# Values of two units from one 512-column product, in a cross-attention kernel on one core

### What is the reference?

```python
# x: 64 x 512; ctx: 6272 x 512; 32 query heads, 8 key/value heads of 128
h = layernorm(x)
q = rope(h @ wq); k = rope(ctx @ wk); v = ctx @ wv        # k and v: 8 heads, 4 query heads share one
o = softmax(q @ k.T / sqrt(128) + mask) @ v
x = x + o @ wo
x = x + gelu(layernorm(x) @ ((w1 @ w2.T) * sparse_mask) + b2)
x = x + mix(layernorm(x))                                  # small 4 x 4 Sinkhorn mixing of four streams
```

### What does the change do?

From the second block on, one product of 512 columns gives the values of two units (four heads) for one key tile; the first block keeps products of 256 columns for one unit. A plan made when the program is built gives each product its slot, its PSUM bank and the places in SBUF (14 places of a key tile and two heads, where there were seven) that have come free. Tiles 3 to 6 of a pair are made in the pair's first unit, tiles 0 to 2 one unit earlier; for the first pair of a block that is the last unit of the block before. In the middle blocks the third unit's last product stands in its second slot, and the last unit's last key product in the last unit's first slot. The raw context gets four places instead of seven, and its splitting starts a slot earlier. The sparse-mix products of the last block spread over both slots of its last unit. The output weights go in nine parts instead of seven.

```diff
+def plan_values():
+    work, seat, count = [[] for _ in range(UNITS * NB)], {}, {}
...
+    def quad(b, q, tiles):
+        b0, g0 = (b, 0) if q else (b - 1, 2)
+        before = [seat[b0, g0 + k, t] for k in range(2) for t in range(KT)]
+        for t in tiles:
+            u = UNITS * b + 2 * q - (1 if t < EARLY_V else 0)
+            piece(u, t if t < EARLY_V else t - EARLY_V, b, [t], [2 * q, 2 * q + 1], sorted(before[2 * t:2 * t + 2]))
+
+    for u in range(UNITS * NB):
+        b, g = u // UNITS, u % UNITS
+        if b == 0:
+            for i in range(4):
+                tiles = list(range(2 * i, min(2 * i + 2, KT)))
+                piece(u, i, 0, tiles, [g], [(KT if g == UNITS - 1 else 0) + t for t in tiles])
+        elif g in (0, 2):
+            quad(b, g // 2, range(EARLY_V, KT))
+        elif g == 1:
+            quad(b, 1, range(EARLY_V))
+        if g == UNITS - 1 and b < NB - 1:
+            quad(b + 1, 0, range(EARLY_V))
...
-        WO_FIRST = [0, 4, 7, 11, 18, 25, 29, 32]
+        WO_FIRST = [0, 4, 7, 11, 15, 18, 22, 25, 29, 32]
...
-        def pe_project_v(pe, b, g, i):
+        def pe_project_v(pe, u, k):
...
+            n = p.units * 2 * DH
+            w = slice(p.unit * 2 * DH, (p.unit + p.units) * 2 * DH)
+            for j, t in enumerate(p.tiles):
                 for c in range(DC):
...
+                    last = split_matmul(p_kv[p.bank][:, j * n:(j + 1) * n], ct_hi[:, c, keys], ct_lo[:, c, keys],
                                         wv_hi[:, c, w], wv_lo[:, c, w], c == 0, c == DC - 1)
...
         def pe_slot(pe, b, g, s, prev=True, last=False):
...
             pe_scores(pe, b, g, s, 0)
...
+            if s == 0 and last and g == UNITS - 1:
+                pe_mix(pe, 0)
+                pe_scores(pe, b, g, s, 1)
+                pe_pv(pe, h - 1, 0)
+                pe_mix(pe, 1)
+                pe_pv(pe, h - 1, 1)
+            elif s == 0 and middle and g == UNITS - 1:
+                pe_project_k(pe, b, g, 3)
+                pe_scores(pe, b, g, s, 1)
+                pe_pv(pe, h - 1, 0)
+                pe_pv(pe, h - 1, 1)
+                for k in values:
+                    pe_project_v(pe, u, k)
+            elif s == 0:
+                if middle and g == UNITS - 2:
+                    values.pop()
+                pe_project_v(pe, u, values.pop(0))
...
+                pe_scores(pe, b, g, s, 1)
...
+            else:
+                nb, ng = (b, g + 1) if g < UNITS - 1 else (b + 1, 0)
+                pe_project_k(pe, nb, ng, 0)
+                queries()
+                pe_scores(pe, b, g, s, 1)
+                pe_project_k(pe, nb, ng, 1)
+                pe_pv(pe, h - 1, 0)
+                if middle and g == UNITS - 2:
+                    pe_project_v(pe, u, values[-1])
+                pe_project_k(pe, nb, ng, 2)
+                pe_pv(pe, h - 1, 1)
+                if not (middle and g == UNITS - 2):
+                    pe_project_k(pe, nb, ng, 3)
...
         def act_slot(b, g, s, prev=True, last=False):
...
+                if s == 0 and g == UNITS - 1:
+                    if start:
+                        values(0)
+                    elif not last:
+                        split_ctx(2, 3)
+                    act_exp(act, b, g, s, 1)
+                    act_plane(act, b, g, s, 1)
...
+                        act_pt(act, h, 0)
+                        values(0, 1)
+                        split_ctx(4, 5)
+                        values(2)
```

More of the change, by code:

```diff
@@ L8 @@
+from collections import namedtuple
 from contextlib import ExitStack
+from itertools import combinations
 import concourse.bass as bass
@@ L33 @@
 QC = HQ // HKV * TOK
-VPIECES = 4
+MIXES = 4
 SCALE = float(DH) ** -0.5
@@ L55, in key_piece, with piece, v_pieces, v_in_bank @@
     return slice(KEY_AT[i % 2], KEY_AT[i % 2 + 1])
-def v_tiles(p):
-    return range(2 * p, min(2 * p + 2, KT))
 PT_TILES = (range(0, 4), range(4, KT))
+VPLACES = 2 * KT
+EARLY_V = 3
+Piece = namedtuple("Piece", "n bank block tiles unit units at step free")
+def plan_values():
+    work, seat, count = [[] for _ in range(UNITS * NB)], {}, {}
+    read_by = [0] * VPLACES
+    done = [0]
+    def piece(u, bank, block, tiles, units, places):
+        done[0] += 1
+        free = max(read_by[n] for n in places)
+        step = places[1] - places[0] if len(places) > 1 else 1
+        work[u].append(Piece(done[0], bank, block, tiles, units[0], len(units), places[0], step, free))
+        for k, n in enumerate(places):
+            t, g = tiles[k // len(units)], units[k % len(units)]
+            seat[block, g, t] = n
+            count[block, g, t] = done[0]
+            read_by[n] = 2 * (2 * (UNITS * block + g) + 1) + (1 if t in PT_TILES[0] else 2)
+    def quad(b, q, tiles):
[16 more added lines that the diff above has]
+            quad(b + 1, 0, range(EARLY_V))
+    return work, seat, count
+V_WORK, V_SEAT, V_COUNT = plan_values()
+def v_pieces(u):
+    return max(p.n for w in V_WORK[:u + 1] for p in w)
+def v_in_bank(u, bank):
+    return max((p.n for w in V_WORK[:u + 1] for p in w if p.bank == bank), default=0)
 LIFT = 32768.0
@@ L149, in perceiver, with raw_of @@
         acc = place("acc", [P, HKV, QC], F32, R_ACC)
-        ctx_raw = place("ctx_raw", [P, KT, DC, P], F32, R_RAW)
-        STAGE_AT = [R_V, R_V + 4096, R_V + 8192, R_PT, R_PT + 4096, R_PT + 8192, R_RAW, R_RAW + 4096, R_RAW + 8192]
+        ctx_raw = place("ctx_raw", [P, 4, DC, P], F32, R_RAW)
+        R_V2 = R_V + 2048 * KT
+        ctx_first = place("ctx_first", [P, KT - 3, DC, P], F32, R_V2)
+        def raw_of(b, t):
+            return ctx_first[:, t - 3, :, :] if b == 0 and t >= 3 else ctx_raw[:, t % 4, :, :]
+        STAGE_AT = [R_V, R_V + 4096, R_V + 8192, R_PT, R_PT + 4096, R_PT + 8192, R_V2, R_V2 + 4096, R_V2 + 8192]
         stage = [place(f"stage{i}", [P, DC, SC], F32, a) for i, a in enumerate(STAGE_AT)]
@@ L164, in both @@
             return place(name, shape, F32, where), place(name + "_lo", shape, F32R, where)
-        WO_FIRST = [0, 4, 7, 11, 18, 25, 29, 32]
+        WO_FIRST = [0, 4, 7, 11, 15, 18, 22, 25, 29, 32]
         WO_PARTS = len(WO_FIRST) - 1
-        wo_early = both("wo_early", [P, 7, D], R_RAW)
+        spare = sorted(V_SEAT[NB - 1, 2, t] for t in range(KT))
+        wo_at = next(c for c in combinations(spare, 3) if c[1] - c[0] == c[2] - c[1])
+        spare = [n for n in spare if n not in wo_at]
+        wo_wv0 = both("wo_wv0", [P, DC, 2, D], R_WV_LO)
+        wo_early = both("wo_early", [P, 3, D], R_RAW)
         wo_wv = both("wo_wv", [P, DC, 2, D], R_WV_HI)
@@ L196, in perceiver @@
         rc = place("rc", [P, 2, BK], F32, R_KT + 4 * 2 * BK)
-        rq = sb("rq", [P, QC])
-        rqs = sb("rqs", [P, QC])
+        rq = place("rq", [P, QC], F32, R_RAW + 3 * 2048)
+        rqs = place("rqs", [P, QC], F32, R_RAW + 3 * 2048 + 1024)
         ident = sb("ident", [P, P])
@@ L373, in load_ctx @@
         def load_ctx(queue, b, t):
-            need(queue, ctx_hi_ready, KT * (b - 1) + t + 1)
-            need(queue, ctx_lo_ready, KT * (b - 1) + t + 1)
-            queue.dma_start(ctx_raw[:, t, :, :],
+            if b == 1 and t == 3:
+                queue.wait_ge(q_lo_ready, HKV)
+            elif b > 0:
+                before = KT * b + t - 4 if t >= 4 else t if b == 1 else KT * (b - 1) + (t + 4 if t < 3 else 3)
+                queue.wait_ge(ctx_hi_ready, before + 1)
+                queue.wait_ge(ctx_lo_ready, before + 1)
+            queue.dma_start(raw_of(b, t),
                          A["ctxT"][:, bass.ds(b * BK + t * P, P)].rearrange("(c p) n -> p c n", p=P)
@@ L453, in _ @@
                         load_stage(3 * (h + 3) + r)
+                if h == HKV - 1:
+                    load_mask(1)
+                turn_probs(h, 0)
                 if h == HKV - 2:
                     load_rope(1)
[L456 to L459, removed]
+                turn_probs(h, 1)
                 row_of_factors(h)
@@ L462, in _ @@
                 if h == HKV - 3:
[L463 to L466, removed]
+                    for t in range(4):
+                        load_ctx(sp, 1, t)
+                if h == HKV - 2:
+                    for t in range(4, KT):
                         load_ctx(sp, 1, t)
@@ L644, in pe_slot @@
             h = 2 * u + s
[L645 to L656, removed]
-            pe_scores(pe, b, g, s, 0)
@@ L659, in pe_slot @@
[L659 to L674, removed]
+            values = list(range(len(V_WORK[u])))
@@ new lines, in pe_slot, with queries @@
+            middle = 0 < b < NB - 1
+            def queries():
+                if b == 0 and h + 2 < HKV:
+                    pe_project_q(pe, h + 2)
+            pe_scores(pe, b, g, s, 0)
+            if s == 0 and last and g == UNITS - 1:
[17 more added lines that the diff above has]
+                pe_scores(pe, b, g, s, 1)
+                if prev:
+                    pe_pv(pe, h - 1, 0)
+                pe_project_v(pe, u, values.pop(0))
+                if prev:
```

(214 more changed lines are left out.)

189 lines of the change are left out of this document (107 added, 82 removed).

### Where does the old version spend its time?

One profiled execution on the slowest core, in us unless ns is written; L12 is line 12 of the kernel. 1 busy time (PEld: TensorE's weight loads), 2 busy tenths in 40 slices (PEclk: granted clock), 3 DMA queues, 4 the chain that ended last, 5 costly groups with the idle time before them and its releaser, 6 DMA issues. The chain is left out here.

```text
span 988.4 us, 16999 instructions
## 1 busy us (share of the span) xinstructions
PE 917.9 (93%) x6065; PEld 857.0 (87%) x6065; DVE 739.9 (75%) x1463; ACT 561.3 (57%) x891; POOL 425.1 (43%) x372
## 2 busy tenths in 40 slices
PE   6999999999999999999999999999999999998500
PEld 5999999999999999999999999999999999967300
DVE  6576779766887668777686777866779767867787
ACT  2365556666676567566576566666567566564200
POOL 3574564334554434554434554434554436700000
PEclk9999999999999999999999999999999999999655
DMA  9568658565556546655556544756645766592000
GB/s 287 142 140 178 126 98 162 107 101 86 119 86 99 114 69 112 102 109 96 85 89 119 107 99 66 123 95 114 97 97 88 129 133 114 82 271 89 1 0 6
DMA packets 272708, 107.14 MB, mean 108 GB/s; under 512 B 219248, under 2 KB 264048, under 8 KB 272624
## 3 DMA queue, kind: packets, MB, share of 16 engines
q1 hardware_dynamic: 270512, 105.01, 55.0%
q10 hardware_dynamic: 2112, 1.05, 0.4%
HBM read 54.45 MB, written 0.19 MB: 55 GB/s over the span
## 5 line engine op out<-in xcount | busy, mean ns | idle before, releaser
L1033 POOL TENSOR_TENSOR rc<-rc,rs 128x512 f32<-128x512 f32 x112 | 157.0, 1402 | 377.4 <-DVE rs L1157 377.4
L535 PE MATMUL p_kv<-wv_hi,ct_hi 128*128 128x256 f32 x784 | 221.7, 283 | 1.2 <-POOL wv_lo L1015 1.2
L537 PE MATMUL p_kv<-wv_hi,ct_lo 128*128 128x256 f32 x784 | 221.7, 283 | 0.0
L536 PE MATMUL p_kv<-wv_lo,ct_hi 128*128 128x256 f32 x784 | 221.7, 283 | 0.0
L1173 DVE SCALAR_TENSOR_TENSOR planes<-scores,planes 128x896 f16<-128x896 f32 x112 | 136.9, 1223 | 77.3 <-ACT planes L846 75.6
L1189 DVE CUSTOM_DVE_ANT_0 scores<-p_s,mask_sb,n_run 128x896 f32<-128x896 f32 x112 | 128.6, 1148 | 50.9 <-PE p_s L537 49.8
L536 PE MATMUL p_kv<-ct_lo,wk_hi 128*128 128x384 f32 (+1 forms) x440 | 160.1, 364 | 0.0
L535 PE MATMUL p_kv<-ct_hi,wk_hi 128*128 128x384 f32 (+1 forms) x440 | 160.0, 364 | 0.0
L537 PE MATMUL p_kv<-ct_hi,wk_lo 128*128 128x384 f32 (+1 forms) x440 | 159.9, 363 | 0.0
L535 PEld LDWEIGHTS p_kv<-wv_hi,ct_hi 128*128 128x128 f32 x784 | 150.2, 192 | 1.5 <-issue 1.5
L537 PEld LDWEIGHTS p_kv<-wv_hi,ct_lo 128*128 128x128 f32 x784 | 150.2, 192 | 0.0
(11 more groups left out here) (191 smaller groups left out, 1706.6 us busy)
## 6 DMA issues: line engine op xcount, KB each, us to landing
ctx_raw<-in_ctxT SPq DMA_DIRECT2D x45, 256.0 KB, 6.2
stage<-in_wq SPq DMA_DIRECT2D x16, 512.0 KB, 7.0
fac_all<-fac_row SPq DMA_DIRECT2D x55, 128.0 KB, 4.1
turned<-planes SPq DMA_TRANSPOSE x224, 3.0
cos_sb<-in_cosT SPq DMA_DIRECT2D x7, 448.0 KB, 3.6
sin_sb<-in_sinT SPq DMA_DIRECT2D x7, 448.0 KB, 5.8
mask_sb<-in_mask SPq DMA_DIRECT2D x14, 224.0 KB, 3.6
stage<-in_wk SPq DMA_DIRECT2D x4, 512.0 KB, 5.7
```

Of the source, the lines that this page charges most:

```text
L535: nc.tensor.matmul(out, w_hi, x_hi, start=start, stop=False)
L536: nc.tensor.matmul(out, w_hi, x_lo, start=False, stop=False)
L537: return nc.tensor.matmul(out, w_lo, x_hi, start=False, stop=stop)
L1033: nc.gpsimd.tensor_tensor(rc[:, i // 2, f], rc[:, i // 2, f], rs[:, i // 2, f], ALU.add).then_inc(k_rotated, 1)
```

### How long did it take before?

| | |
|---|---|
| time, median of 3 runs (lowest to highest) | 991.53 us (990.53 to 991.76) |
| profiled execution: its own time, its span | 990.23 us, 988.4 us |
| TensorE busy, matmuls | 917.9 us, 93% of the span |
| VectorE busy | 739.9 us, 75% |
| ScalarE busy | 561.3 us, 57% |
| GpSimd busy | 425.1 us, 43% |
| mean granted TensorE clock | 0.966 |

### What was predicted before the run?

TensorE was taken to set the pace, counted from one matmul's start to the next. From 991.5 us, 9.3 us less for wide products and 2.5 us back for losses gave about 984.7 us, between 980.5 and 990.

### Faster or slower?

New time over old: 1.005, so close to no change.

| | before | after |
|---|---|---|
| time, median of 5 runs (lowest to highest) | 990.56 us (990.51 to 991.76) | 996.24 us (993.76 to 997.79) |
| ratio, 95% interval | | 1.005 (1.004 to 1.0061) |
| profiled execution: its own time, its span | 990.23 us, 988.4 us | 997.14 us, 995.4 us |
| TensorE busy, matmuls | 917.9 us | 912.1 us |
| VectorE, ScalarE, GpSimd busy | 739.9, 561.3, 425.1 us | 743.0, 564.6, 433.9 us |

The change made the kernel slower by 0.5%. It also spread the runs: 4.0 us between the fastest and the slowest, where it was 1.3 us.

What follows compares the result with a forecast made beforehand.

Steps and rivals of the forecast that it cites:

- What the wide product is worth: Value products from the second block on: one wide for two narrow saves 9.2 ns, about 9.3 us over 1008 pairs.
- The slots of a middle block keep some 13 to 16 us of TensorE work: Middle blocks: moving one value piece and one key piece by a slot keeps each slot between some 13 and 16 us.
- the chain from scores to turned probabilities still fits: Middle blocks: after the pieces move, the chain from scores to turned probabilities still fits the slots; no time given.
- 2.5 us of the gain are lost, at the end and in short waits at the block changes: Last unit and block changes: 2.5 us of the gain taken as lost there and added back to the time.
- The strongest way to the other side: Block changes: context split late, 2.5 us waits in five middle blocks, 2 us at the end, 996.7 us; slower 0.09.
- TensorE gets early to the end of the last unit, as its values are gone: Last unit: only sparse-mix products fill, TensorE arrives early, and splitting output weights decides more of the end; no separate size.
- The nine parts of the output weights: End of the last unit: nine parts let some splitting of output weights start earlier; no separate size.

### Why was the prediction wrong?

The forecast was 984.7 us, faster by 0.6%; the kernel became slower by 0.5%. The main cause is that TensorE waits about 2 us at each change of block, 10 us over the five middle blocks, as much as the wide products save there. Changing the order of two steps, one load and one pair of sums, with the same products in the same slots, brought the kernel from 996.2 to 986.8 us. The rest of the miss is that the value products that left the last unit shortened it by less than half of their time; that is worked out from the profiles, and no run put them back.

- **What the wide product is worth: right, and a little small.** The forecast took 9.2 ns for one wide product in place of two narrow ones, from start to start, not 176 ns from the busy times, 9.3 us in all. After, 36 wide products start 228 ns apart, and where each was split again into two narrow ones, a slot with four pieces grew by 0.54 us, 11 ns a pair. The products of a middle block fell from 118.56 to 116.6 us, which is 11.7 ns for each of its 168 pairs. The Trainium skill, in "TensorE: Matmul & The Clock Gate", section "Back-to-back issue gap", gives an isolated gap of N/2.4 + 2.5 ns, that is 109 ns at 256 columns and 216 ns at 512; the traces have 119 and 228 to 229 ns. Estimated by that formula a pair would save 2.5 ns, and it saved 9 to 12.

- **The slots of a middle block keep some 13 to 16 us of TensorE work, the chain from scores to turned probabilities still fits, and 2.5 us of the gain are lost, at the end and in short waits at the block changes: this step failed, in its size.** The waits in the middle blocks alone are 9.8 us. The work in each slot fitted, the order did not. It was judged from the work in a slot, and the question was when each input of the slot's first products can be there. Two waits came out of it. In the last unit's first slot the piece (the products that fill one PSUM bank) between the two score products is now a key piece of 2.1 us, where a value piece of 2.9 us stood, and VectorE, still busy with the sums of the slot before, starts the masking about 1.5 us late: 0.9 us lost in every middle block. In its second slot the key product of the last context tile waits for a load: 0.3 to 1.8 us, 5.4 us over the five blocks. The raw context has four places instead of seven, so that tile's load cannot start before the split of an earlier tile is done at 515.0 us, and in the queue of SyncE it stood behind two transposes of 3.4 us and was issued at 519.2. Issued ahead of them, it cost no wait any more and the kernel took 990.6 us; with the sums moved behind the masking as well, 986.8 us; with the sums moved alone, 997.5 us, for TensorE then only came earlier to the second wait.

- **The strongest way to the other side, as named, was the right one.** It said that the next block's context must now be split ahead of value products and behind the turned probabilities on ScalarE, with 2.5 us of waiting a block and 996.7 us; 2.0 us a block and 996.2 us were measured. Its detail was off: ScalarE's order was not what held the tile, for ScalarE sat idle 4.64 us until the load landed. That its time came within 0.5 us is partly luck: it put 2 us on the end, where 5.5 us were lost, and took a smaller gain from the wide products. It got a chance of 0.09, and the cut from seven raw places to four, which the description of the change names, was not weighed at all.

- **TensorE gets early to the end of the last unit, as its values are gone: right, but it was not counted against the first block.** Seen as a sum over the kernel, 10.1 us of narrow value products leave the last unit, and 8.2 us of wide ones enter the first block, which TensorE paces (139.2 to 148.3 us, of which 1.5 us is lost at its end). The last unit with the output product became only 4.6 us shorter (56.1 to 51.5 us). Up to the last scores ScalarE and VectorE set the pace there: with one and a half of the mix products put behind the last scores, TensorE waited 4.9 us for the masking and the last score product came 0.4 us earlier, not 3 to 4. So moving value products out of the last unit moved them from a stretch where they were half hidden to one where they are paid in full; by this sum 5.5 us are lost this way. It is also most of why the kernel with both orders changed is only 4.2 us faster than before and not 9: in its profile the middle blocks give 8.3 us and the last unit 4.8, and the first block takes 9.6.

- **The nine parts of the output weights** were not tried by themselves. The stretch from the last score product to the end of the output product was 37.0 us before and 36.5 us after, so little was gained there. As mix products left that stretch as well, what the nine parts are worth is open.

- **The start** was 2.1 us longer in the profiled execution after, but between 29.3 and 31.8 us in six profiled executions whose code up to there is the same. So much varies from one execution to another; whether the change made the start vary more, the one profile of before cannot say.

- **The end of the first block** was not in the forecast. TensorE waits there between 0.4 and 1.9 us in the six profiles whose order is the same up to there, 1.2 us in the changed kernel, for values that stand on VectorE behind a context tile. That tile's load was issued at 159.1 us, behind transposes and the factors, and ScalarE was idle 6.4 us until it landed. No run moved this load. Where the wait was longest, 1.9 us, the clock fell behind it and the slot lost 3.7 us in all.

Left open: what the 5.5 us of the last unit would be with the value products left there, and what the kernel with narrow products waited for in its runs of 1007 to 1012 us.

### What carries over to other kernels?

When a product that paces the kernel is made cheaper and the work is also put in another order, cost the two apart: the saving from start to start, and for each slot the time at which its first inputs can be there, followed back through every in-order queue, that of the transfers too. A buffer that gets fewer places turns a load that was never seen into one that has a latest time; put it in its queue ahead of whatever may hold that queue. And work should not be moved out of a stretch that another engine paces into one that the cheapened engine paces.

### What did the runs show of the hardware?

A transpose between SBUF places occupied SyncE's queue for 1.24 us (median of those recorded in the changed kernel), and the pairs at the block changes shown above for 3.4 and 3.6 us. The issue of a plain load of a context tile took 0.4 us; a load behind such a pair starts that much later.

The granted clock of TensorE fell behind some waits, and then the wait cost more than itself. Stretches of the kernel with one and a half mix products put behind the last scores (us, TensorE, its weight loads, VectorE, ScalarE and GpSimd busy, then the granted clock, the DMA share and GB/s):

```profile
861.00:867.00 6.00, 1.47 (x9) 1.02 (x7) 3.65 (x7) 3.92 (x5) 2.79 (x1) 0.90 1.18 264
867.00:876.00 9.00, 8.64 (x26) 5.57 (x27) 4.36 (x10) 8.41 (x13) 2.18 (x2) 0.69 0.65 209
876.00:890.00 14.00, 14.00 (x63) 9.42 (x63) 9.46 (x17) 7.92 (x12) 2.99 (x1) 1.00 1.06 314
```

After a wait of 4.88 us the clock was 0.69 over the next 9 us, with the lower level of 1.2 GHz in part of them: two score products of 512 columns behind the wait started 0.43 us apart (867.95 and 868.38 us) instead of 0.23. Without the wait, in the kernel with both orders changed, the same stretches have 1.00.

The same at the end of the first block, in the kernel with the one load issued earlier (TensorE alone, then the granted clock, the DMA share and GB/s):

```profile
165.00:170.00 5.00, 3.11 (x9) 0.75 0.12 36
170.00:175.00 5.00, 5.00 (x26) 0.91 0.02 5
```

The wait was 1.89 us, and the slot lost 3.7 us: key products of 512 columns behind it started 0.43 us apart, with the clock at its lower level.
